# Three of four input images read as contiguous blocks instead of padded rows, in a gated channel-attention kernel on eight cores

**Trace summary.** One profiled execution on the slowest core, in us unless ns is written; L12 is line 12 of the kernel. 1 busy time (PEld: TensorE's weight loads), 2 busy tenths in 40 slices (PEclk: granted clock), 3 DMA queues, 4 the chain that ended last, 5 costly groups with the idle time before them and its releaser, 6 DMA issues.

```text
span 202.5 us, 1224 instructions; the slowest of 8 cores (200.8 to 202.5 us)
## 1 busy us (share of the span) xinstructions
PE 152.6 (75%) x354; PEld 73.0 (36%) x354; DVE 72.2 (36%) x82; ACT 73.0 (36%) x89; POOL 4.9 (2%) x11
## 2 busy tenths in 40 slices
PE   1002157999999999999999999999999999930000
PEld 0000153444644454445445444544454454400000
DVE  4920001243223226741343294323228739320000
ACT  0046759865020049973001999400069000000000
POOL 8100000000000000000000000000000000000000
PEclk9999999988888888888888888888888888875555
DMA  5999999999999999999979999999999999999996
GB/s 139 252 295 320 337 346 333 346 343 340 332 354 346 350 330 374 388 356 324 346 186 314 295 327 327 393 392 364 359 346 340 354 358 350 346 359 359 327 361 262
DMA packets 6472, 67.18 MB, mean 332 GB/s; under 512 B 578, under 2 KB 578, under 8 KB 1602
## 3 DMA queue, kind: packets, MB, share of 16 engines
q1 hardware_dynamic: 6464, 67.11, 97.0%
q10 hardware_dynamic: 2, 0.00, 0.0%
HBM read 33.55 MB, written 33.55 MB: 331 GB/s over the span
## 4 chain that ended last, share of the span: by engine, by line
PE 74%; DMA 9%; ACT 2%; issue 2%; DVE 1%; SPq 0%; DVEq 0%; ACTq 0%
PE att L384 67%; DMA img<-x 9%; PE z_left L353 2%; PE z_left L358 2%; PE z_right L374 2%; ACT sum_junk L232 1%; PE z_left L366 1%; DVE img L306 1%; ACT prob L244 0%; DVE prob L299 0%; ACT tanh_q L239 0%; SPq L155 0%; DVE left_rep L287 0%; DVE half_q L292 0%; DVE inv_total L297 0%
## 5 line engine op out<-in xcount | busy, mean ns | idle before, releaser
L384 PE MATMUL att<-img,prob 128*128 128x512 f32 x256 | 137.3, 703 | 1.0 <-DVE prob L299 1.0
L384 PEld LDWEIGHTS att<-img,prob 128*128 128x128 f32 x256 | 56.1, 223 | 71.8 <-issue 71.8
L306 DVE SCALAR_TENSOR_TENSOR img<-att,img 128x1024 f32<-128x1024 f32 x32 | 39.1, 1223 | 79.1 <-PE att L384 79.1
L232 ACT ACTIVATE sum_junk<-img 128x2048 bf16<-128x2048 f32 x32 | 61.1, 1909 | 6.4 <-DMA img<-x 4.2
L250 ACT ACTIVATE gain<-z_right,half_bias 128x2 f32<-128x2 f32 x4 | 1.1, 262 | 58.0 <-PE z_right L374 58.0
L353 PE MATMUL z_left<-band_q,left_rep 128*128 128x256 f32 x16 | 6.3, 508 | 20.1 <-DVE left_rep L287 20.0
L321 DVE TENSOR_SCALAR img<-img,gain 128x4096 f32<-128x4096 f32 x8 | 18.5, 2349 | 0.4
L353 PEld LDWEIGHTS z_left<-band_q,left_rep 128*128 128x128 f32 x16 | 3.6, 244 | 23.3 <-issue 23.1
L287 DVE TENSOR_SCALAR left_rep<-ones,left_sum 128x128 f32<-128x128 f32 x8 | 2.6, 342 | 14.9 <-ACT sum_junk L232 14.9
L239 ACT ACTIVATE tanh_q<-z_left,half_bias 128x258 f32<-128x258 f32 x4 | 1.9, 476 | 14.8 <-PE z_left L358 14.8
L232 ACT ACTIVATION_READ_ACCUMULATOR sum_junk<-img 128x1 f32 x32 | 6.0, 187 | 0.0
(11 more groups left out here) (18 smaller groups left out, 13.1 us busy)
## 6 DMA issues: line engine op xcount, KB each, us to landing
img<-x SPq DMA_DIRECT2D x16, 2048.0 KB, 31.9
out<-img SPq DMA_DIRECT2D x12, 2048.0 KB, 26.9
out<-img SPq DMA_DIRECT2D x8, 1024.0 KB, 10.4
taps_row<-conv ACTq DMA_DIRECT2D x1, 0.0 KB
```

The source lines that it names most:

```text
L232: nc.scalar.activation(sum_junk[:, :], img[:, n % SLOTS, FIRST_TILE[side] + t, s * SUM:(s + 1) * SUM], ACT.Copy, accum_out=into[:, t, s:s ...
L306: nc.vector.scalar_tensor_tensor(xl, att[:, (n * G + g) % GBUF], 1.0, xl, ALU.add, ALU.mult)\
L384: att_mm = nc.tensor.matmul(att[:, group % GBUF, d, :], prob[:, n % 2, c, d * P:(d + 1) * P], img[:, n % SLOTS, c, g * GC:(g + 1) * GC], s ...
```

**Starting point.**

| what | value |
|---|---|
| time, median of 2 runs | 204.41 us (204.34 to 204.48) |
| profiled execution, its own time | 204.16 us |
| its span, slowest core | 202.5 us (cores: 200.8 to 202.5) |
| PE busy | 152.6 us, 75% |
| ACT busy | 73.0 us, 36% |
| DVE busy | 72.2 us, 36% |
| DMA | 67.18 MB, mean 332 GB/s, 6472 packets |
| HBM | 33.55 MB read, 33.55 MB written |
| mean granted TensorE clock of the cores | 0.815 to 0.820 |

**Task.**

```python
g = mean(xl, (H, W)); q = sigmoid(conv1d(g, w_q, b_q))
qk = softmax((q[:, :, None] * q[:, None, :]).reshape(N, Ch * Ch)).reshape(N, Ch, Ch)
value = xl.transpose(0, 2, 3, 1).reshape(N, H * W, Ch)
att = einsum('npc,ncd->ndp', value, qk).reshape(N, Ch, H, W)
x1 = xl * att
gl = mean(xr, (H, W)); al = sigmoid(conv1d(gl, w_loc, b_loc)).reshape(N, Ch, 1, 1)
x2 = xr * al + xr
out = concatenate([x1, x2], axis=1) + x
```

**Patch.** The program gets two input arrays: `first`, the first image of each core in padded rows as before, and `x`, the other three images with their channels in order, so that a tile of 128 channels is one contiguous block of 2 MB. Every load of a tile takes its source from one or the other. The host prepares the arrays. The output stays in padded rows, and the order of the issues, the waits and all computation stay as they were.

```diff
-def gated_channel_kernel(nc: bass.Bass, x: bass.AP, conv: bass.AP, out: bass.AP, channels: int):
+def gated_channel_kernel(nc: bass.Bass, first: bass.AP, x: bass.AP, conv: bass.AP, out: bass.AP, channels: int):
...
-    N, P, ROW = x.shape
+    N, P, ROW = out.shape
...
-    x_t = x[:, :, 0:TILES * HW].rearrange("n p (t c) -> n t p c", t=TILES)
+
+    first_t = first[:, 0:TILES * HW].rearrange("p (t c) -> t p c", t=TILES)
+    rest_t = x.rearrange("n (t p) h w -> n t p (h w)", p=P)
+
+    def x_t(n, tile):
+
+        return first_t[tile] if n == 0 else rest_t[n - 1, tile]
+
...
-                        sp.dma_start(img[:, n % SLOTS, tile, lo:hi], x_t[n, tile, :, lo:hi]).then_inc(done, 16)
+                        sp.dma_start(img[:, n % SLOTS, tile, lo:hi], x_t(n, tile)[:, lo:hi]).then_inc(done, 16)
...
-    x = dram("x", [images, PARTITIONS, row], "ExternalInput")
+    first = dram("first", [PARTITIONS, row], "ExternalInput")
+    x = dram("x", [images - 1, channels, height, width], "ExternalInput")
...
-    rows = np.zeros((x.shape[0], PARTITIONS, row + ROW_PAD), x.dtype)
-    rows[:, :, :row] = x.reshape(x.shape[0], tiles, PARTITIONS, -1).swapaxes(1, 2).reshape(-1, PARTITIONS, row)
-    in_maps = [{"x": rows[core * images:(core + 1) * images], "conv": conv} for core in range(NCORES)]
+    first = np.zeros((NCORES, PARTITIONS, row + ROW_PAD), x.dtype)
+    first[:, :, :row] = x[::images].reshape(NCORES, tiles, PARTITIONS, -1).swapaxes(1, 2).reshape(NCORES, PARTITIONS, row)
+    in_maps = [{"first": first[core], "x": np.ascontiguousarray(x[core * images + 1:(core + 1) * images]), "conv": conv}
+               for core in range(NCORES)]
```

More of the change, by code:

```diff
@@ L419, in build_program @@
     row = channels // PARTITIONS * height * width + ROW_PAD
-    x = dram("x", [images, PARTITIONS, row], "ExternalInput")
+    first = dram("first", [PARTITIONS, row], "ExternalInput")
+    x = dram("x", [images - 1, channels, height, width], "ExternalInput")
     conv = dram("conv", [2, taps + 1], "ExternalInput")
     out = dram("out", [images, PARTITIONS, row], "ExternalOutput")
-    gated_channel_kernel(nc, x, conv, out, channels)
+    gated_channel_kernel(nc, first, x, conv, out, channels)
     return nc
```

**After the run.** Change in run time: +0.76%.

The changed kernel takes 205.47 us (median; 204.89 to 206.67) against 204.21 us for the kernel before in the same comparison: a ratio of 1.0076, with a 95% interval of 1.0054 to 1.0098. It is a small loss, clear of noise.

What follows compares the result with a forecast made beforehand. The prediction took the transfer engines to bound the kernel from first load to last store, with TensorE setting a floor. 204.4 us less 0.7 us for quicker in-order loads gave 203.7 us, in 8 of 10 cases between 199.5 and 207.5 us.

Steps and rivals of the forecast that it cites:

- the sign of the load rate: Loads of images two to four: in-order source about 1% quicker, 0.7 us less in the queue, as likeliest case.
- the scattered source costs nothing visible against the stores: Load rates before the change: 338 GB/s with loads alone, 344 to 353 GB/s with loads and stores mixed.
- The transfers bound the kernel to its end: First load to last store: transfer engines 97 to 100% busy in nearly every stretch, working 23 us after TensorE's last product.
- TensorE's chain is not what the change touches: TensorE, 32 to 179 us without a gap: starts from the first image's left half, which keeps its padded rows.
- the tail of stores: After TensorE's last product at 179 us: 23 us of piled-up stores, where nearly all of the 0.7 us gain would appear.
- The small size: Whole kernel: 0.7 us gain, from 25.2 MB taking about 73 us of the queue at 344 GB/s.
- The range: Total time: 199.5 to 207.5 us in 8 of 10 cases, around 203.7 us.
- The way to the other side that was named: Block loads at power-of-two distances meet in memory: 8% slower, 5.8 us more queue, 210 us; slower by over 2%: 0.21.

Runs made afterwards that it cites:

- run 1: Two arrays kept, but padded rows in both, against the kernel before on its own chip: 205.31 us, ratio 0.9991 (0.9973 to 1.0009).

**Why the prediction was wrong.**

**The step that failed: the sign of the load rate.** The prediction took a load from one contiguous block of 2 MB to be about 1% quicker than one from pieces 66 KB apart, "from fewer scattered addresses". No row showed that; it was a guess, and it is the other way round. From 20 to 70 us the mean of eight cores fell from 340.8 to 337.2 GB/s, by 1.1%, and from 105 to 130 us from 321.1 to 315.9, by 1.6%. Between these stretches and after them, until 180 us, the rate did not fall: 339.9 before and 340.9 GB/s after the change from 70 to 105 us, 358.8 and 359.9 from 130 to 180 us.

What the prediction gave in support, that the scattered source costs nothing visible against the stores, came from a misread row. It took 344 to 353 GB/s for loads and stores mixed. On the slowest core of the kernel before the loads of the first three images land until 81.0 us and the first store lands at 87.1 us, so 344 (40 to 60 us) is loads alone; from 140 to 160 us the loads are over, so 353 is stores alone. Loads were the slower kind, at 338 to 344 GB/s; that too says nothing about how a block compares with rows.

**The main cause.** The loads of images two to four run 1 to 2% slower from compact blocks of 2 MB than from scattered rows, and the transfers bound the kernel. The layout was tested by itself: with the two arrays kept and padded rows in both, the ratio to the kernel before was 0.9991 (0.9973 to 1.0009), so the split costs nothing. With rows of exactly 64 KB, without padding, it was 1.0001 (0.9983 to 1.0018), against 1.0068 (1.0040 to 1.0096) for the changed kernel on the same chip. With only the fourth image in blocks it was 1.0025 (1.0005 to 1.0044), and the rate was lower where that image is loaded (317.0 GB/s against 323.4 with the unpadded rows) and not from 20 to 70 us.

The lower rate comes with long packets. From 20 to 70 us 0.1% of the 16 KB packets took over 1500 ns in the kernel before and 2.3% in the changed one. These last 1851 ns on average and alone would raise the mean by about 25 ns; the median fell from 701 to 649 ns, and the mean of all rose from 767 to 776 ns, by 1.2%, about as much as the rate fell. So a few much longer packets outweigh many that are a little shorter. Why they arise, and what is special in the compact block, in the memory or on the way to it, no run shows.

**The sum.** In the two load stretches (340.8 - 337.2) GB/s x 50 us + (321.1 - 315.9) GB/s x 25 us = 0.18 + 0.13 = 0.31 MB per core are lost, or 0.9 us at 345 GB/s. In the same execution the other stretches gave more than half of it back: at 180 us, 0.13 MB more was left than before (7.06 against 6.93 MB), which is 0.4 us, and the mean span of the cores rose by 0.4 us, from 201.7 to 202.1. On the second chip the same reading, against the unpadded rows of 64 KB, gives 0.44 MB or 1.3 us, and the mean spans of these two executions differ by 1.3 us (201.2 and 202.5). Single executions thus scatter, but in each the missing bytes account for the mean span.

Over all runs on the second chip the mean span of all cores rose by 0.9 us, from 201.5 to 202.4 us. The metric is the slowest core, and it rose by more, from 202.6 to 204.0 us: in an average run it was 1.1 us above the mean of its cores before and 1.7 us after. So some 0.9 us of the 1.45 us measured there are a lower rate on all cores, and the rest is a wider spread between them. The prediction had no term for the spread, and its cause is open: on a third chip it was 1.6 us before, 1.5 us with blocks of 18 KB pitch and 2.1 us with all four images in blocks, and on the second chip, with only the fourth image in blocks, it made up the whole loss.

**What held.** The transfers bound the kernel to its end and TensorE's chain is not what the change touches, as the prediction said. On the slowest core of the profiled execution TensorE even ended 1.4 us earlier than before, 177.5 against 178.9 us, and the span was 1 us longer; over the eight cores its last product ended at about 177.5 us on average in both kernels. A change of the load rate is paid in the tail of stores: on that core it grew from 23.6 to 26.0 us, of which 1.4 us is TensorE's earlier end. The small size followed from that and from the 25.2 MB concerned. The range, 199.5 to 207.5 us, held the time by its width: it was drawn around a gain, and a loss came.

**The way to the other side that was named.** The prediction's rival was that power-of-two distances make the engines meet in the same parts of the memory, with 8% slower loads and 210 us. Its sign was right, but its size was not, and the mechanism is refuted for this case in both directions: rows 64 KB apart, a power of two, lose nothing, and blocks with a pitch of 18 KB still lose 0.23% (0.05 to 0.42) and have the long packets (1.6%). Whether a pitch of 18 KB in a block is somewhat better than 16 KB is open. On one chip the blocks of 18 KB pitch and a kernel with all four images in blocks of 16 KB pitch loaded at 335.6 and 335.9 GB/s from 20 to 70 us; their mean spans were 202.8 and 202.7 us, their ratios 1.0023 (1.0005 to 1.0042) and 1.0049 (1.0031 to 1.0068).

The Trainium skill, DMA: Bandwidth & Descriptors, section "Latency and other measured facts", reports copies between HBM tensors that slow down at large power-of-two row pitches, from 207 GB/s at 512 KiB to 103 GB/s at 4 MiB, and advises to pad the pitch by a few KiB or to lay tiles out contiguously. Its smallest pitch is eight times the one here: at 64 KB the runs show no such loss (1.0001), and the second piece of advice cost 0.7 to 0.8%. The measurement decides for this case: the rows were the better layout, and their padding did nothing.

**What to carry to other kernels.**

When a kernel ends in a tail of transfers, ask only what a change does to their rate and bytes, and read that rate over all cores in the stretch where those transfers run: 1 to 2% in 75 us decided this one. A contiguous source is not by itself quicker than large scattered pieces (16 KB each here), and a padding should be tested against the same layout without it before it is believed. Where an experiment changes both the addresses and the form of an access pattern, it needs a control that has the new form without the new addresses.

**What the runs showed of the hardware.**

Writing the source as 16 x 8 pieces of 16 KB instead of 128 such pieces, so that neighbouring pieces go to partitions 8 apart, brought the loads from 340 down to 214 to 218 GB/s (24 to 36 us, core 0) with the engines shown as busy throughout; 80% of the 16 KB packets that started between 20 and 38 us took over 1100 ns, against 6% in the kernel before. It did so for compact blocks with a pitch of 16 KB (ratio 1.1946), with 18 KB (1.1987, two runs) and for rows over 8.6 MB (1.1932). Which partitions each transfer engine then serves the records do not show, and the form was not run without the new order, so the mechanism stays open.

The same bytes at the same share of busy time moved at rates 1 to 2% apart: the DMA share of the two load stretches read 0.97 to 1.01 over all cores of both kernels, so only the GB/s and the times of the packets told them apart.
